# A convolution block: two first taps change engines, and GELU, tap products and matmul blocks are placed anew

**Profile.** How to read it: one execution, slowest core, us unless ns; L and a number is a source line. 1 busy time by engine, 2 the same in 40 slices (tenths; PEclk the granted TensorE clock), 3 DMA queues, 4 the chain that set the end, 5 groups by cost and what they waited for, 6 DMA issues and landing times.

```text
span 994.9 us, 10237 instructions; the slowest of 8 cores (980.7 to 994.9 us)
## 1 busy us (share of the span) xinstructions
PE 631.3 (63%) x3796; PEld 584.6 (59%) x3796; DVE 793.9 (80%) x846; ACT 425.9 (43%) x723; POOL 83.8 (8%) x83
## 2 busy tenths in 40 slices
PE   0000000000201999998998998998998998998995
PEld 0000000000100999998998998988988988987553
DVE  4887988788778257886998988988988988986884
ACT  0000000000100355666776776777777767665350
POOL 0000000000000000010140120120210210310010
PEclk9999999999999999998998999999999999995997
DMA  8999999999996221156697795796895895891287
GB/s 254 345 344 338 338 346 343 330 343 345 332 341 214 61 68 52 62 94 82 147 185 130 148 241 147 182 219 162 191 242 152 172 223 149 182 202 78 37 264 221
DMA packets 61493, 206.68 MB, mean 208 GB/s; under 512 B 27828, under 2 KB 29956, under 8 KB 41732
## 3 DMA queue, kind: packets, MB, share of 16 engines
q1 hardware_dynamic: 43348, 157.46, 47.6%
q0 software_dynamic: 18096, 48.57, 27.2%
HBM read 155.68 MB, written 25.17 MB: 182 GB/s over the span
## 4 chain that ended last, share of the span: by engine, by line
PE 52%; DMA 28%; DVE 12%; issue 4%; ACT 2%; SPq 1%; ACTq 0%; DVEq 0%
DMA t_buf<-in_x_all 25%; PE ps L597 9%; PE ps L660 8%; PE ps L625 7%; PE ps L626 7%; PE ps L627 7%; DVE y L1035 5%; DVE acc L1109 3%; PE ps L692 2%; PE ps L610 2%; PE ps L693 2%; PE ps L694 2%; PE ps L695 2%; PE ps L696 2%; PE ps L715 2%
## 5 line engine op out<-in xcount | busy, mean ns | idle before, releaser
L1109 DVE SCALAR_TENSOR_TENSOR acc<-t_buf,taps,acc 128x2048 f32<-128x2048 f32 (+4 forms) x224 | 387.0, 1736 | 23.6 <-ACT acc L853 20.5
L597 PE MATMUL ps<-dft_s,xt 128*128 128x128 f32 x870 | 127.6, 285 | 266.4 <-DMA xt<-in_x_px 249.1
L1035 DVE BATCH_NORM_STATS2 y<-t_buf 128x6 f32<-128x512 f32 x384 | 236.9, 681 | 57.0 <-DMA t_buf<-in_x_all 56.6
L597 PEld LDWEIGHTS ps<-dft_s,xt 128*128 128x128 f32 x870 | 120.4, 200 | 273.1 <-DMA xt<-in_x_px 250.3
L753 ACT ACTIVATE bx_hi<-ps 128x384 fp32r<-128x384 f32 x145 | 71.6, 494 | 276.3 <-PE ps L597 272.3
L625 PE MATMUL ps<-wi_hi,bx_hi 128*128 128x384 f32 x435 | 164.0, 377 | 8.1 <-DVE tf L1088 6.0
L626 PE MATMUL ps<-wi_lo,bx_hi 128*128 128x384 f32 x435 | 151.2, 348 | 0.0
L627 PE MATMUL ps<-wi_hi,bx_lo 128*128 128x384 f32 x435 | 151.0, 347 | 0.0
L1088 DVE TENSOR_TENSOR tf<-ps,fil 128x384 f32<-128x384 f32 x145 | 80.0, 552 | 47.3 <-PE ps L627 46.9
L660 PE MATMUL ps<-dftt_s,tf 128*128 128x128 f32 (+1 forms) x816 | 110.0, 280 | 10.6 <-DVE tf L1088 10.6
L660 PEld LDWEIGHTS ps<-dftt_s,tf 128*128 128x128 f32 x816 | 107.4, 198 | 13.1 <-DVE tf L1088 13.1
(11 more groups left out here) (72 smaller groups left out, 639.2 us busy)
## 6 DMA issues: line engine op xcount, KB each, us to landing
t_buf<-in_x_all SPq DMA_DIRECT2D x94, 1024.0 KB, 16.0
xt<-in_x_px SPq DMA_DIRECT2D x72, 384.0 KB, 3.8
acc<-tmp POOLq DMA_DIRECT2D x24, 1024.0 KB, 8.6
y<-in_x_own POOLq DMA_DIRECT2D x18, 1024.0 KB, 12.1
out<-y SPq DMA_DIRECT2D x18, 1024.0 KB, 5.9
out<-y SPq DMA_DIRECT2D x6, 512.0 KB, 2.9
t_buf<-in_x_all SPq DMA_DIRECT2D x8, 256.0 KB, 15.6
y<-in_x_own POOLq DMA_DIRECT2D x3, 600.0 KB, 12.0
```

The lines of the kernel that those rows point to most:

```text
L597: mm = nc.tensor.matmul(dft_bank(n)[:, k * P:(k + 1) * P], xt[:, u % XRING, q, k * P:(k + 1) * P], dft_s[:], start=(k == 0), stop=(k == KT ...
L1035: ins = nc.vector.bn_stats(bnst[:, at:at + 6], ring[:, n % RING, i * BN:(i + 1) * BN])
L1109: nc.vector.scalar_tensor_tensor(dst, src, weight, dst, ALU.mult, ALU.add).then_inc(tap[k], 1)
```

**Old kernel.**

| what | value |
|---|---|
| median time (lowest to highest of three) | 1002.23 us (1001.76 to 1068.05) |
| profiled execution: time, span of its slowest core | 996.71 us, 994.9 us |
| busy share of the span: PE, DVE, ACT, POOL | 63%, 80%, 43%, 8% |
| 500 to 850 us, busy of 350: PE, DVE, ACT | 325.3, 307.9, 252.1 us |
| one pair through forward and mixing, nothing between (starts 610.81 and 613.22) | 2.41 us |
| one inverse (8 records), one out product (5 x 0.23) | 0.89 us, 1.16 us |
| forward starts on the chain around a strip's start | 590.64 and 605.86 us |

**Task.**

```python
# x: (2, 384, 256, 256) float32, P = 8
h = _gn(x)                                        # group norm, 32 groups
t = jnp.einsum('bchw,oc->bohw', h, w_in)          # 384 -> 384
tf = jnp.fft.rfft2(8x8 patches of t) * fft_filter # filter in frequency
t = jnp.fft.irfft2(tf)
t = depthwise 3x3 convolution of t with w_dw      # padding 'SAME'
x1, x2 = t[:, :192], t[:, 192:]
g = gelu(x1) * x2
return x + jnp.einsum('bchw,oc->bohw', g, w_out)  # 192 -> 384
```

**Modification.** In windows 2 to 7 VectorE makes the first tap of tile three (it made that of tile one), and ScalarE the center of tile one (it made that of tile three). ScalarE's tasks are placed anew: the third and fourth tap products (`m[2]`, `m[3]`) and GELU of tile three (`g2nd`) stand earlier in a strip. All inverses of a part follow its second pair, all out products its fourth, and 3, 4 and 5 out products go to a strip's parts instead of 2, 4 and 6. The last pixels of x for the end are loaded into `tmp`, as soon as GELU of window 7 is done, and no longer into `y` after the stores.

```diff
-OUT_FROM = {1: 0, 2: 2, 3: 6}
+OUT_FROM = {1: 0, 2: 3, 3: 7}
...
     slots = [[] for _ in range(MOST)]
-    if len(pairs_of(g + 1)) < NPAIR:
-        slots[1], slots[3] = inverses, outs
-        return slots
-    last = len(pairs_of(g + 1)) - 1
-    for i, name in enumerate(inverses):
-        slots[min(i, 2) if S else 1].append(name)
-    for i, name in enumerate(outs):
-        slots[max(0, last - (len(outs) - 1 - i))].append(name)
+    slots[1], slots[3] = inverses, outs
     return slots
...
+def vector_first(w):
+    return 2 if 2 <= w < NW - 3 else 0
...
-    return (8 if tile else 9) - len(dma_taps(tile, w))
+    return (9 if tile == vector_first(w) else 8) - len(dma_taps(tile, w))
...
             rows, cols = area(w)
-            return y_last[:, m:m + 1] if w == NW - 1 else y[:, m, rows, cols]
+            if w == NW - 2:
+                return tmp[:, m // 2, SR // 2 * (m % 2):SR // 2 * (m % 2 + 1)]
+            return y[:, m, rows, cols]
...
-                for m in range(KT):
-                    sp.wait_ge(stored[m], (NW - 3) * 16)
+                sp.wait_ge(gelu_ready, (NW - 3) * 2)
                 sp.wait_ge(b_done, PAIRS)
...
-                        if (S, p) == (NW - 2, 1):
+                        if (S, p) == (NW - 3, 1):
                             load_late_x()
...
                 elif w == 2:
                     between = (
-                        (l1[:1], l1[1:], c2[:1], c2[1:], m[0]),
-                        (m[1][:1], m[1][1:], c1[:1], c1[1:], []),
-                        ([], [], m[2][:1], m[2][1:], []),
-                        (m[3][:1], m[3][1:], g2nd[:1] + h0, g2nd[1:] + h1 + h2, l2),
+                        (l1[:1], l1[1:], m[0][:1], m[0][1:], []),
+                        (c0[:1], c0[1:], m[1][:1], m[1][1:], []),
+                        (c1, m[2], m[3][:1], m[3][1:], []),
+                        (g2nd[:1], g2nd[1:], h0 + h1, h2, l2),
                     )
                 else:
                     between = (
-                        (c2, m[0], before[:1], before[1:], []),
-                        (l1[:1], l1[1:], c1[:1], c1[1:], []),
-                        (m[1][:1], m[1][1:], m[2][:1], m[2][1:], []),
-                        (m[3][:1], m[3][1:], g2nd[:1] + h0, g2nd[1:] + h1 + h2, l2),
+                        (m[0], before[:1], before[1:], m[1][:1], []),
+                        (l1[:1], l1[1:], c0, m[1][1:], []),
+                        (c1, m[2], m[3][:1], m[3][1:], []),
+                        (g2nd[:1], g2nd[1:], h0 + h1, h2, l2),
                     )
...
-                    steps = [lambda o=centers[0]: first(o)] if k == 0 else []
+                    steps = [lambda k=k, o=centers[0]: first(k, o)] if k == vector_first(w) else []
```

More of the change, by code:

```diff
@@ L247, in vector_taps @@
         return 0
-    return (8 if tile else 9) - len(dma_taps(tile, w))
+    return (9 if tile == vector_first(w) else 8) - len(dma_taps(tile, w))
 def centers_before(tile, w):
-    return w - (sum(v < w for v in TENSOR_WINDOWS) if tile == 1 else 0)
+    return sum(tile != vector_first(v) and not (tile == 1 and v in TENSOR_WINDOWS) for v in range(w))
 def taps_before(tile, w):
@@ L404, in y_of @@
         def y_of(w, m):
+            if w == NW - 1:
+                return y_last[:, m:m + 1]
             rows, cols = area(w)
-            return y_last[:, m:m + 1] if w == NW - 1 else y[:, m, rows, cols]
+            if w == NW - 2:
+                return tmp[:, m // 2, SR // 2 * (m % 2):SR // 2 * (m % 2 + 1)]
+            return y[:, m, rows, cols]
         def own(x, w, m):
@@ L847, in center @@
                     wait(act, halo_ready, win_strip(w) * KT)
-                    wait(act, g1_ready if k == 1 else g2_ready, there_before(w) * 2)
+                    wait(act, (g_ready, g1_ready, g2_ready)[k], there_before(w) * 2)
                 dst, src, weight = dw_ops(w, k)[0][0]
@@ L862, in product @@
                 use = PRODUCTS.index((w, k, i))
+                if h == 0 and n == 0:
+                    act.wait_ge(emptied, t_there(w))
+                    wait(act, halo_ready, win_strip(w) * KT)
                 if h == 0 and use >= TMPS:
@@ L927, in _ @@
                 l1, l2 = halves(leading_part, w - 1, 1), halves(leading_part, w, 2)
-                c1, c2 = halves(center, w, 1), halves(center, w, 2)
+                c0, c1, c2 = (halves(center, w, k) for k in range(KT))
                 if w in TENSOR_WINDOWS:
@@ L1090, in window, with first @@
             def window(w):
-                def first(op):
+                def first(k, op):
                     dst, src, weight = op
@@ L1097, in first @@
                     wait(dve, halo_ready, win_strip(w) * KT)
-                    wait(dve, g_ready, there_before(w) * 2)
-                    nc.vector.tensor_scalar(dst, src, weight, None, ALU.mult).then_inc(tap[0], 1)
+                    wait(dve, g_ready if k == 0 else g2_ready, there_before(w) * 2)
+                    nc.vector.tensor_scalar(dst, src, weight, None, ALU.mult).then_inc(tap[k], 1)
                 def other(k, n, op):
                     dst, src, weight = op
-                    if n == 0:
+                    if n == 0 and k != vector_first(w):
                         dve.wait_ge(center_ready[k], centers_before(k, w + 1))
```

**After the run.** Run time went down by 1.4%.

The changed kernel takes 988.65 us (median; 985.97 to 1008.13) against 1002.0 us; ratio 0.986, 95% interval 0.9826 to 0.9893. It is faster by 13.4 us, about twice the 7 us of the forecast. (Each median includes one execution in the chip's disturbed state, 1008.13 and 1068.05 us; the ratio leaves these out, and by it the gain is 14 us.)

A forecast was written before the change was run, and what follows sets the result against it. TensorE was taken to set the pace between 430 and 850 us, with a stall at each strip's start. 1002 - 35 - 8 - 3 + 42 gave about 998, lowered to 995 us for less traffic; 8 times in 10 between 967 and 1013.

The forecast's parts named there:

- TensorE sets the strips: Between 430 and 850 us a strip's matmuls add up to 66 us, but a strip takes 73.4 us.
- the stall was a wait of another engine: At each strip's start ScalarE waits 5.5 us for VectorE's remainder of tile three; splits queue behind it and TensorE stands, six times.
- the new wait: Third and fourth tap products come before tile three's DMA adds free their buffers: 6 to 8 us in six strips, 42 us back.
- the stalls that went: At the strips' starts, up to 5 of 6 stalls go, 35 us, and the last is shortened, 3 us.
- the pixels: In the tail, the 9.9 us wait for the last pixels goes; counted as 8 us.
- lighter traffic: The DMA adds should meet less traffic, so the forecast says 995 us instead of about 998 us.
- The way to the other side: Later out products delay residual adds and tile one's adds; ScalarE waits for both, a strip takes 77 us: 1020 us.
- The blocks: The blocks of matmuls in the strips were counted as nothing.

**Why the sum was half the gain.**

**What moved the time.** Of the 13.4 us that the change gained (1002.0 to 988.65 us), 9.4 us are the last pixels: the kernel before with that part alone took 992.95 us against 1002.33 us. The strips, which most of the diff is about, gave almost nothing, because gains of 44 us and a cost of 40.8 us nearly cancel. The cost is the new places of the third and fourth tap products, where ScalarE stands waiting for DMA adds: with these products put one to two pairs later, and GELU of tile three one place later, the changed kernel took 947.87 us, 40.8 us less. The largest gain is that of the two first taps: moving them alone took 26.6 us off the kernel before (975.76 us), although its products, at their old places, waited 37.3 us for DMA adds. Pixels and taps together would leave some 966 us; the other 18 us down to 947.87 us came with the rest of the change (the first two products and GELU of tile three sooner, the blocks of matmuls), which was not taken apart. With the taps moved alone, tile three's taps end 32.3 us into most strips; in the changed kernel, with the products early or later, 28.7 us, so that the adds start sooner.

The table has the terms by stretch, from the starts of the first pair's forward matmuls of each strip (and of the summed taps, the matmuls by which TensorE makes the taps of tile two at the end), on the slowest core of each profile. The columns are single executions of 996.71, 990.02 and 947.56 us; the 390.2, 397.3 and 394.4 us ahead of window 1, which the change does not touch, are left out.

| stretch, us | before | changed | changed, products later |
|---|---|---|---|
| window 1 | 60.7 | 59.8 | 59.8 |
| window 2 | 68.3 | 65.5 | 61.0 |
| windows 3 to 6 | 294.7 | 301.3 | 269.3 |
| window 7 until the first summed taps | 104.7 | 97.4 | 93.1 |
| first to second summed taps | 27.5 | 25.9 | 25.9 |
| second summed taps to the end | 48.7 | 41.0 | 42.0 |
| sum | 604.6 | 590.9 | 551.1 |

**Right: TensorE sets the strips, and the stall was a wait of another engine.** The forecast summed a strip's matmuls to 66 us, and put the rest of the 73.4 us that a strip took down to ScalarE: it waited for VectorE at a strip's start, before its center tap of tile three, and the splits for TensorE stood behind it. With the products later, a strip takes 66.6 to 68.5 us, and in two of the four strips of windows 3 to 6 TensorE is busy for 66.6 of 66.6 us.

**Right: the new wait.** It was forecast that the tap products would come to their buffers before DMA adds had left them, and that this costs 42 us in six strips. ScalarE's wait for these adds rose from 0.8 to 57.6 us, twelve times, the splits stood behind it in its list, and putting the products later gave 40.8 us back. Two sizes in that chain held too: tile three's taps were to end some 29 us into a strip and ended after 28.7 us (629.71 less the strip's start at 601.0 on the slowest core); an add was to take 9.7 us and took 9.2 and 10.7 us (629.71 to 638.93, 703.15 to 713.81). That the sum fits so well is in part luck. The forecast had 7 us in each of six strips; against the kernel with the products later, the changed one lost 8.0 us a strip in windows 3 to 6 (301.3 to 269.3 us) and some 4.4 us in each of the two at the ends (65.5 to 61.0, 97.4 to 93.1 us), and with the products later 14.4 us of ScalarE's waits were still left. By the diff the third product's halves moved ahead by one and two places (there is one per pair), and the fourth's by two, where the forecast had two to three pairs for both.

**The step that failed, a term mis-sized: the stalls that went.** The forecast took the six waits of ScalarE for VectorE (32.8 us) for all that there was to gain at the strips' starts: five of them, 35 us, and 3 us of the sixth, 38 us. From the kernel before to the changed one with the products later, the strips gained 44 us. Of these, 25.4 us in windows 3 to 6 and 11.6 us in the stretch of window 7, where the six waits lay, are 37 us, as forecast. (The two first taps moved alone, with product waits of their own, gave 27 us over all strips, so part of this came with the rest of the change.) The 7.3 us in window 2's stretch were not in the forecast, which took only the wait with the most time in the list, that of ScalarE for VectorE. In window 2 the same dependence stood the other way round, and was overlooked: VectorE waited for ScalarE's center of tile three, its filter step came late and TensorE stood 4.56 us. These are waits of the kernel before from 450.8 to 519.2 us:

```profile
DVE acc L1109 <- ACT acc L853: 7.9, 1, 7.9
PE ps L625 <- DVE tf L1088: 4.6, 1, 4.6
```

With the first taps moved and the products later, neither is among the waits of that stretch; with the first taps moved alone it took 62.0 us instead of 68.3 us.

**Nearly right: the pixels.** 8 us were counted, 9.4 us were measured. VectorE's whole wait on the slowest core (9.9 us in that profile, up to 11.6 us on others) was the nearer figure.

**The sum.** Forecast: 38 and 8 off, 42 on, with 3 us for lighter traffic: 7 us less. Measured: about 44 and 9.4 off, 40.8 on, and some 2.5 us in two stretches that were not counted (60.7 to 59.8 and 27.5 to 25.9 us): 15 us less by these terms, 13.4 us as measured. No term was off by more than 7 us, but the forecast was the small difference of two terms of 40 us: 6 us more in one of them, the stalls that went, are most of the way from 7 us to 13.4 us.

**The way to the other side** was that late residual adds delay tile one's adds until a strip takes 77 us. Two strips do take 77 to 79 us, but not for that: with the out products dealt out as before the kernel took 990.16 us, the same, and with the products later and the out products still in blocks the strips took 66.6 to 68.5 us. Long and short strips alternate in the changed kernel (78.5, 73.4, 77.3, 72.1 us): in the long ones the first add of tile three took 10.8 and 10.7 us, in the short ones 9.2 and 9.3 us, and ScalarE waited longer for it. What slows the adds in every other strip stays open.

**The blocks** of inverses and out products were counted as nothing, and 988.65 and 990.16 us, with and without them, overlap in their intervals.

**What to carry to other kernels.**

A task that overwrites a buffer has an earliest useful place in an engine's list, set by when the last reader lets go; put ahead of it, it stops all that stands behind it. When strips get shorter, list these places anew in the time of the new strip: with the first taps moved alone, the third product, which had waited at most 0.5 us for its DMA add in strips of 73 to 75 us, waited 3.8 to 4.8 us at the same place in strips of 69 us. And where a forecast is the difference of two large terms, look through every strip for the stalls of either, the odd first one too (here 7.3 us).

**What the runs showed of the hardware.**

- The adds of 1,024 KB from one SBUF buffer into another took 8.0 us (median from issue to landing) in the changed kernel, 8.0 to 9.0 us over all kernels here, and each is waited for before the next of the same tile. The Trainium skill (DMA: Bandwidth & Descriptors, Anatomy of one DMA — SWDGE (gpsimd) path) fits a transfer on GpSimd's path as 2.0 us plus its bytes over 436e3; by that, 1,048,576 bytes would be an estimate of 4.4 us. The measured adds take about twice that, and the measurement decides here.
- TensorE's granted clock fell after a stall. In the changed kernel it was at 1.00 (2.4 GHz) up to 650 us, while TensorE was busy for 1.74 us of the last 4; then 0.53, close to the lower level of 1.2 GHz, and 0.81; and from 656 us, with TensorE busy throughout, 1.00 again; after the stall of 2.14 us, which ended at 641.58 us, it had stayed at 1.00 (columns as in the view by stretches above: window, length, busy PE, PEld, DVE, ACT and POOL, clock, DMA share, GB/s):

```profile
646.00:650.00 4.00, 1.74 (x8) 1.07 (x6) 3.19 (x2) 3.29 (x6) 0.00 (x0) 1.00 0.01 0
650.00:652.00 2.00, 1.42 (x3) 1.16 (x4) 0.00 (x0) 1.50 (x4) 1.18 (x3) 0.53 0.00 0
652.00:656.00 4.00, 4.00 (x23) 3.78 (x22) 0.35 (x1) 1.27 (x3) 0.73 (x1) 0.81 0.79 123
656.00:660.00 4.00, 4.00 (x29) 4.00 (x28) 4.00 (x4) 3.41 (x6) 0.00 (x0) 1.00 0.95 217
```

  Over a whole strip of 77.3 us the mean was 0.93, over one of 66.6 us without a stall 1.00, and the same matmuls were busy 4.6 us longer in the former (71.19 against 66.60 us). So a stall of TensorE in this kernel cost more than its idle time.
- One load's wait differed from core to core between 2.3 and 11.6 us in one execution, with the same program, and the cores with the short waits were done some 10 us sooner (980.7 and 981.2 us against 991.6 to 994.9 us).
